# Value rounds of the narrow blocks: two pairs become four single rounds at even units

### What is the reference?

```python
q = (x @ Wq.T).reshape(d, n, h)          # d = 128 heads, n = 2708, h = 8
k = (x @ Wk.T).reshape(d, n, h)
v = (x @ Wv.T).reshape(d, n, h)
a = jnp.einsum('dnh,dmh->dnm', q, k) * scale
a = a + adj + adj
a = jax.nn.softmax(a, axis=2)
out = jnp.einsum('dnm,dmh->dnh', a, v)
out = out.reshape(n, h * d)
x = layernorm(x + out @ Wo.T)
```

### What was edited?

In the narrow blocks (REST) rounds 0, 1, 2 and 3 stand alone behind units 4, 6, 8 and 10; rounds 4 and 5 stay together behind unit 1 of the next head. ScalarE's eviction of the previous head's sums (keep_sums) now stands ahead of the seed of unit 4 and no longer behind it, since round 0 overwrites psO earlier. The wait ahead of the first exponential of a head asks for one round less. The wide blocks keep their order.

```diff
--- before.py
+++ after.py
@@ -375,7 +375,7 @@
 
             if s.kind is MAIN:
                 return {3: (0,), 5: (1,), 7: (2,), 9: (3,), 10: (4,)}.get(u, ())
-            return {5: (0, 1), 9: (2, 3)}.get(u, ())
+            return {4: (0,), 6: (1,), 8: (2,), 10: (3,)}.get(u, ())
 
         def spread(n, u):
 
@@ -937,7 +937,7 @@
                         if rounds_at(s, u) and 0 in rounds_at(s, u):
                             pe.wait_ge(v_padded, turn + 1)
                         for rnd in rounds_at(s, u):
-                            if u == UNITS - 1:
+                            if u == UNITS - 1 and s.kind is MAIN:
                                 pe.wait_ge(exp_done[s.j], UNITS - 1)
                             values(s, rnd, turn == 1 and after)
                         for n, c in here[early:]:
@@ -1145,18 +1145,21 @@
                     for u in range(UNITS):
                         slot = pair(s.j, u)
                         if u == 0:
-                            act.wait_ge(pv_rounds, ROUNDS * turn + ROUNDS - 2)
+                            act.wait_ge(pv_rounds, ROUNDS * turn + ROUNDS - 3)
                         act.wait_ge(logits, UNITS * turn + u + 1)
                         if not is_seeded(u):
                             act.wait_ge(added, 5 * turn + u // 2 + 1)
                         act.activation(probs[:, u, :, 0:w], psS[:, slot:slot + 2, 0:w], ACT.Exp, scale=2.0)\
                             .then_inc(exp_done[s.j], 1)
+                        if u == 2 and s.kind is REST and before:
+                            act.wait_ge(pv_rounds, ROUNDS * turn + ROUNDS)
+                            keep_sums(before)
                         if u in (0, 2, 4, 6, 8):
                             act.wait_ge(exp_done[s.j], u + 1)
                             if first_of_block(s):
                                 wait_tables(act, s, u + 2)
                             seed(s, u + 2)
-                        if u == (0 if s.kind is MAIN else 2) and before:
+                        if u == 0 and s.kind is MAIN and before:
                             act.wait_ge(pv_rounds, ROUNDS * turn + ROUNDS)
                             keep_sums(before)
                         if u == UNITS - 2 and n1:
```

### What did one profiled run look like?

The page is one execution under the profiler, slowest core; times in us unless marked ns, Lnnn a source line. Parts: engine busy times, 40 slices in busy tenths (PEclk is TensorE's granted clock), DMA queues, the critical chain, the costliest instruction groups (busy, mean ns, idle before and its releaser), DMA issues. The chain is left out here.

```text
span 14100.1 us, 289877 instructions
## 1 busy us (share of the span) xinstructions
PE 13411.9 (95%) x87490; PEld 5732.1 (41%) x87490; DVE 12462.4 (88%) x39683; ACT 12318.1 (87%) x14308; POOL 4830.1 (34%) x9238
## 2 busy tenths in 40 slices
PE   6889999999999999999999999999999999999998
PEld 4333333333333333333333333333344444444445
DVE  3789999999999998999999999999989999899995
ACT  2679999999999999999999999999988888888883
POOL 0023333333333333333333333333333333333331
PEclk8899999999999999999999999999999999999999
DMA  7533333332222223222222322222232222322224
GB/s 259 192 94 60 60 61 61 61 92 57 56 55 55 56 56 86 56 56 56 56 56 56 87 55 56 56 56 56 56 86 73 72 72 73 88 73 73 73 72 142
DMA packets 1192204, 1064.74 MB, mean 76 GB/s; under 512 B 721704, under 2 KB 1017656, under 8 KB 1185256
## 3 DMA queue, kind: packets, MB, share of 16 engines
q1 hardware_dynamic: 1192080, 1063.19, 29.3%
HBM read 967.10 MB, written 107.16 MB: 76 GB/s over the span
## 5 line engine op out<-in xcount | busy, mean ns | idle before, releaser
L1451 DVE CUSTOM_DVE_ANT_0 arena<-psP,arena 128x452 f32<-128x452 f32 (+3 forms) x16896 | 9979.4, 622 | 1155.3 <-PE psP L859 1008.2
L1152 ACT ACTIVATE arena<-psS 128x1024 f32<-128x1024 f32 (+1 forms) x8448 | 7593.8, 916 | 992.1 <-PE psS L864 651.7
L859 PE MATMUL psP<-arena 72*128 72x452 bf16 (+1 forms) x16893 | 5521.1, 362 | 265.6 <-DVE part_max L1451 240.1
L864 PE MATMUL psS<-arena 75*128 75x512 bf16 (+1 forms) x16896 | 5272.2, 356 | 176.4 <-ACT psS L1130 120.2
L1130 ACT ACTIVATE psS<-arena 128x1024 f32<-128x1024 f32 (+1 forms) x4608 | 4272.0, 927 | 203.2 <-DMA arena<-in_adj 53.6
L898 PE MATMUL psO<-arena 128*32 128x512 f32 (+4 forms) x36864 | 4008.3, 522 | 1.4 <-ACT arena L1152 1.2
L859 PEld LDWEIGHTS psP<-arena 72*128 72x128 bf16 (+1 forms) x16893 | 1737.9, 105 | 4408.0 <-DVE part_max L1451 3414.3
L1264 POOL TENSOR_TENSOR arena<-arena 9x512 f32<-9x512 f32 (+1 forms) x2304 | 2621.3, 1138 | 184.7
L1472 DVE TENSOR_TENSOR psS<-psS,arena 128x512 f32<-128x512 f32 (+1 forms) x3840 | 2425.1, 632 | 30.7 <-PE psS L864 29.8
L888 PE MATMUL psS<-ident,arena 128*128 128x128 f32 (+1 forms) x14080 | 2117.0, 268 | 0.0
L864 PEld LDWEIGHTS psS<-arena 75*128 75x128 bf16 x16896 | 1596.2, 99 | 1262.1 <-ACT psS L1130 393.4
(11 more groups left out here) (125 smaller groups left out, 2362.5 us busy)
## 6 DMA issues: line engine op xcount, KB each, us to landing
arena<-k_parts SPq DMA_DIRECT2D x1536, 380.8 KB
arena<-in_adj SPq DMA_DIRECT2D x57, 1354.0 KB, 9.5
arena<-q_parts SPq DMA_DIRECT2D x3072, 24.0 KB
arena<-v_tiles SPq DMA_DIRECT2D x768, 88.0 KB, 2.9
arena<-adj_t SPq DMA_DIRECT2D x27, 1536.0 KB
arena<-q_parts SPq DMA_DIRECT2D x1536, 15.5 KB
adj_t<-arena SPq DMA_DIRECT2D x15, 1536.0 KB
q_parts<-arena SPq DMA_DIRECT2D x33, 512.0 KB, 6.1
```

Of the source, the lines that this page charges most:

```text
L859: pe.matmul(psP[0:r, c % 3, 0:w], q_max[s.j][0:KQ, t * P:t * P + r], k_max[s.j][0:KQ, cc * CW:cc * CW + w], start=True, stop=True).then_in ...
L864: return pe.matmul(psS[:, pair(s.j, u) + x, 0:kind.w].rearrange("p (t n) -> p t n", t=kind.nt), k_exp[s.j][0:KQ + 3, c * P:(c + 1) * P], q ...
L1152: act.activation(probs[:, u, :, 0:w], psS[:, slot:slot + 2, 0:w], ACT.Exp, scale=2.0)\
L1451: dve.tensor_tensor_reduce(junk[0:r, c % 3, 0:w], psP[0:r, c % 3, 0:w], adj_rows[0:r, t, cc * CW:cc * CW + w], 1.0, LOWEST, ALU.add, ALU.m ...
```

### What were the times without the change?

| what | value |
| --- | --- |
| time, median of 3 runs | 14094.0 us (14093.82 to 14103.32) |
| profiled execution, its own time | 14102.0 us |
| its span in the trace | 14100.1 us |
| mean granted TensorE clock over the span | 0.986 |
| busy over the span: PE, DVE, ACT, POOL | 95%, 88%, 87%, 34% |
| busy from 2000 to 9000 us (wide blocks): PE, DVE, ACT | 6824.37, 6418.47, 6500.03 us |
| busy from 10800 to 11800 us (narrow blocks): PE, DVE, ACT | 951.90, 907.26, 876.94 us |
| granted clock in these two stretches | 1.00, 1.00 |

### What happened to the run time?

Run time stayed within half a per cent, up by 0.19%.

| kernel | median us | runs | ratio to before (95% interval) |
| --- | --- | --- | --- |
| before | 14099.49 (14093.33 to 14105.47) | 20 | 1 |
| changed | 14122.06 (14110.55 to 14175.55) | 20 | 1.0019 (1.0013 to 1.0025) |

The change costs about 23 us (18 to 35 us by the interval), or 0.09 us for each of the 256 narrow heads. The profiled execution took 14126.65 us, with a span of 14124.7 us and a mean granted clock of 0.985 (0.986 before).

The account below looks back on a forecast made before the run. It took waits between engines, none saturated, to bound the narrow blocks. Costs of 0.30 and 0.33 us less 0.65 us, plus an earlier last exponential, gave 0.07 us a head, 18 us: 14076 us, range 13990 to 14150 us.

Parts of the forecast that it names:

- The picture: Narrow blocks: no engine saturated, engines wait for each other, VectorE 0.97 us a head for scores, partly from 1.32 us pair bursts.
- The price of lone rounds: Narrow heads: two lone rounds take 1.52 us against 1.32 us for a pair, 0.15 us of it counted; 0.30 us a head.
- The price of the eviction ahead of the seed: At unit 4: the 0.43 us eviction ahead of the seed lengthens TensorE's 0.42 us wait by about 0.33 us.
- The gain: From unit 4 to the next head's unit 0: about 0.65 us of TensorE's waits for exponentials, seeds and score banks go.
- The sum: Each narrow head: 0.30 + 0.33 - 0.65, or nothing, and a little more gain; 0.07 us a head faster, 18 us in all.
- a gain for an earlier end of the last exponential: End of a narrow head: the last exponential ends earlier, a little more gain, making the total 0.07 us a head.
- The way to a slower kernel that was named: Narrow heads: later unit 4 starves VectorE, half the waits go; 0.3 us a head longer, 14170 us; slower in general had 0.25.
- Its other half: Behind unit 4, in the case of a slower kernel: only half of TensorE's waits go.

### Why was the prediction wrong?

The change makes the kernel 0.19% slower because of where it puts the lone rounds. Three kernels between the one before and the changed one split the effect into four steps. Making the two pairs into lone rounds, behind units 5, 7, 9 and 10, gives a gain of 75 us (14025 us). Putting the eviction of the sums ahead of the seed of unit 4 as well gives another 24 us (14001 us). Moving round 0 from unit 5 to unit 4 then costs 53 us (14055 us), and moving rounds 1 and 2 from units 7 and 9 to units 6 and 8 costs 67 us (14122 us, the changed kernel). So the placement in even units costs some 121 us, the main cause, and it takes back all of a gain of 98 us. These are differences of medians over five to 20 executions with unlike granted clocks. The heads between the switches of the blocks, where the clock of these traces is full, give the four steps as a gain of 82 and one of 36 us, then a cost of 74 and one of 68 us (median time from eviction to eviction 13.66, 13.34, 13.20, 13.49 and 13.75 us, times 256): the same signs and order, a gain of 118 us and a cost of 142 us.

The mechanism, as the traces show it: an odd unit goes through all three engines, TensorE's plain logit, VectorE's add, ScalarE's exponential, and then frees banks for later units. A lone round in the even unit ahead of it delays that logit by 0.8 us (0.71 us from unit 4 to unit 5 without it, 1.50 us with it). VectorE then stands idle ahead of the add: 0 us in 1000 us with the pairs or with lone rounds behind 5, 7, 9 and 10, 39 us with round 0 alone in an even unit, 64 us in the changed kernel. Behind an odd unit the same round falls in part into time in which the next even unit would have had to wait for its seed: behind unit 5, in the kernel of 14001 us, that is 0.39 of its 0.69 us. Letting VectorE do one more chunk ahead of the adds of units 5 and 9 took most of that idle time away and left the time at 14132 us: VectorE waited for scores instead, and exponentials and seeds came later. So the idle time is a mark of the late logit, and moving the add by one chunk wins nothing back. That the logit's lateness is the whole of the cost is argued from these waits; shown by the times is that the placement costs it.

That VectorE stops at an add whose input is not ready is also what the Trainium skill says in PSUM — Partial Sum Buffer, Engine vs sequencer instructions: the queues of VectorE, ScalarE and GpSimd are strict FIFO. The trace agrees: it shows 63.6 us idle ahead of the adds in 1000 us, with no score reduction taken up in the meantime.

Point by point:

- The picture: no engine is saturated, waits between engines bound the narrow blocks, and part of them comes from the bursts of the pairs. Right. VectorE's wait for scores fell from 71.0 to 18.8 us in 1000 us, and the split by itself gained 75 us. But VectorE's idle time as a whole went only from 89.2 to 82.4 us in the changed kernel.
- The price of lone rounds, two of which cost more than a pair: 0.30 us a head. Right in kind, too small. With the starts of the units, a pair behind unit 5 takes 1.34 us and one behind unit 9 1.38 us (2.11 and 2.34 us, less 0.77 and 0.96 us for these units without a round), and the four lone rounds behind units 5, 7, 9 and 10 take 0.78, 0.83, 0.83 and 0.74 us. The difference is 0.46 us a head. Only the products' own bursts were counted (0.69 us from start to start against 1.25 us for a pair), not that a score ahead of or behind a burst takes longer, too (0.28 and 0.23 us from its start to the next one, 0.19 us elsewhere).
- The price of the eviction ahead of the seed: unit 4 comes 0.33 us later, and that counts in full. The first half was too large (0.17 us), the second wrong: with the pairs kept, the same move left the time at 14102 against 14100 us, with a median head 0.07 us shorter and a lower granted clock, and among lone rounds it gained 24 us. Unit 5 has to wait for exponential 3 in any case, which comes 0.16 us sooner, since the eviction fills the time in which the seed waits for the end of exponential 2.
- The gain: the waits of TensorE behind unit 4 go, 0.65 us a head. This is the step that failed. The forecast found these waits by a walk through TensorE's units and let all of them go; it had no term for an add, an exponential or a seed that comes later because a round in an even unit holds back the logit behind it. Measured against the same parts where they run without a wait (0.68 us for unit 4 with its scores, 0.96 us for unit 7, and so on), there were 1.13 us of waits behind unit 4 before (0.07 us of it between the next unit 0 and unit 1, where the forecast did not look), and 0.60 us are still there in the changed kernel: 0.23 us in unit 8 and 0.37 us in unit 10 and ahead of the next unit 0. So there was more to win than was forecast, and only 0.53 us went. In the kernel with lone rounds behind odd units and the eviction ahead of the seed, about 0.03 us is left.
- The sum: 0.46 + 0.17 - 0.53 = 0.10 us longer a head, or 26 us for 256 heads, against 23 us measured. (The waits are what the other parts leave of a head, so the sum must come near the time and does not test it.) The forecast was 0.07 us shorter a head, 18 us the other way. Of the 0.17 us between them 0.12 us are the waits that stayed, and 0.05 us are a gain for an earlier end of the last exponential, which was added without a working and shows up in no term here. The errors in the two prices, 0.16 us each, cancel, which is luck. The time lies within the forecast range.
- The way to a slower kernel that was named, a later unit 4 that starves VectorE of scores, is not what happened: VectorE's waits for scores fell, and the new ones stand ahead of its adds. Its other half, that only half of the waits of TensorE go, fits (0.53 of 1.13 us). The direction of that warning was right; the place was wrong, and so was the size, 0.3 us a head against 0.09 us.

The granted clock is not the main cause, but it has a part. Between the switches of the blocks, where both traces show a full clock, a head is 0.09 us longer. At the switches the clock falls, and not alike: from 10345 to 10370 us it is 0.63 in the changed kernel and 1.00 before. The last wide eviction starts at 10341.3 us there (10345.6 us before), the first narrow one at 10363.8 us (10359.8 us before), so this fall costs some 8 us. Over all executions, those with a mean granted clock of 0.986 take 14120 us in the changed kernel and 14103 us before, and those with 0.987 take 14114 and 14098 us (the kernel before as it ran beside the other kernels). So at equal clock 16 to 17 of the 23 us stay.

### What carries over to other kernels?

When a block of filler work is cut up and spread over a pipeline of several engines, the place of each piece matters as much as its length: put it behind the instruction whose result starts the longest chain on other engines, and ahead of one that would have to wait anyhow. Walk the change for all engines, not for the busiest alone; a wait removed on one can be replaced by a new one ahead of an instruction that had none. An independent instruction between two dependent ones of the same engine can cost less than its duration, so a longer wait that it makes elsewhere is no proof of a loss. And when two kernels take the same time, compare the length of the repeated part and the clock before saying that a change does nothing: here one was shorter by 0.07 us a head and lost that to falls of the clock.

### What did the runs show of the hardware?

- A round of four 32-row products in fp32 takes 0.69 us from its start to that of the next matmul when it is alone, and 0.62 us in a pair (1.25 us for two), at 330 columns. In the wide blocks a lone one takes 1.00 us at 512 columns and 0.58 us at 256, so 1.64 ns a column and 0.16 us fixed (worked out from these two). The Trainium skill says in FP8 and Floating Point Precision, TensorE Precision Notes, that a true fp32 product takes four passes through the array. An estimate from that page, with the four products of a round side by side in the array and one cycle a column for each pass, is four cycles a column; at the 2.4 GHz that the granted clock of 1.00 stands for, that is 1.67 ns. The trace agrees with its 1.64 ns.
- On ScalarE an activation that depends on a 660-column one starts 0.75 us after it, an independent one after 0.61 to 0.66 us. The 0.43 us eviction thus added only 0.19 us between exponential 2 and the seed (0.94 us from start to start, 0.75 us without it), and it shortened the way to exponential 3 by 0.16 us.
- A fall of TensorE's granted clock can be seen in the records of a single head: from 11560 to 11580 us, in the kernel with the moved eviction alone, the granted clock is 0.66, and the head there takes 19.5 us from eviction to eviction, against 13.6 us for the others.
